# An adaLN block with attention and experts: the opening's scale columns as matrix products, plain normalised tokens as keys, and gate rows in two halves

**Profile.** The page is one execution under the profiler, slowest core; times in us unless marked ns, Lnnn a source line. Parts: engine busy times, 40 slices in busy tenths (PEclk is TensorE's granted clock), DMA queues, the critical chain, the costliest instruction groups (busy, mean ns, idle before and its releaser), DMA issues.

```text
span 166.0 us, 3198 instructions; the slowest of 8 cores (164.1 to 166.0 us)
## 1 busy us (share of the span) xinstructions
PE 153.6 (93%) x931; PEld 140.8 (85%) x931; DVE 97.0 (58%) x222; ACT 89.7 (54%) x159; POOL 63.9 (38%) x48
## 2 busy tenths in 40 slices
PE   6409999999999999999999998999999999999992
PEld 6307998788899898998898897999999999999981
DVE  0046183578405851077519946479999999982312
ACT  0122067747847669467759212298789965632220
POOL 1012035556999969999999501000000000000000
PEclk9965699999999999999999997899999999999999
DMA  1899999999954200079999005999999100000000
GB/s 34 143 314 310 339 328 319 338 343 320 320 196 139 124 6 0 0 254 268 267 344 333 27 0 151 246 295 333 346 330 349 52 0 0 0 4 0 0 0 32
DMA packets 8048, 29.89 MB, mean 180 GB/s; under 512 B 992, under 2 KB 1504, under 8 KB 7520
## 3 DMA queue, kind: packets, MB, share of 16 engines
q1 hardware_dynamic: 8032, 29.69, 55.8%
HBM read 29.56 MB, written 0.13 MB: 179 GB/s over the span
## 4 chain that ended last, share of the span: by engine, by line
PE 88%; DMA 6%; DVE 2%; issue 1%; SPq 0%; ACT 0%; POOLq 0%; DVEq 0%
PE bank L1155 7%; PE bank L1156 7%; PE bank L1164 7%; DMA wmod_scale_a<-scale_a 6%; PE bank L1197 5%; PE bank L937 5%; PE bank L953 4%; PE bank L1004 4%; PE bank L1005 4%; PE bank L1011 4%; PE bank L902 4%; PE bank L985 4%; PE bank L904 4%; PE bank L903 4%; PE bank L1027 3%; PE bank L1177 3%
## 5 line engine op out<-in xcount | busy, mean ns | idle before, releaser
L667 DVE TENSOR_TENSOR gu_lo<-gu,we_hi 128x768 fp32r<-128x768 f32 x24 | 26.1, 1098 | 0.0
L522 ACT ACTIVATE we_hi<-gu 128x768 fp32r<-128x768 f32 x32 | 25.3, 846 | 0.0
L1155 PE MATMUL bank<-we_hi,h_hi 128*128 128x384 f32 x64 | 23.8, 372 | 0.0
L1156 PE MATMUL bank<-gu_lo,h_hi 128*128 128x384 f32 x64 | 21.7, 339 | 0.0
L861 DVE SCALAR_TENSOR_TENSOR hidden<-bank,kept,silu_g 128x96 f32<-128x96 f32 x64 | 15.8, 314 | 7.7 <-PE bank L1164 6.3
L386 POOL TENSOR_TENSOR probs<-probs,row_inv 128x512 f32<-128x512 f32 x16 | 16.5, 1046 | 4.3 <-DVE row_inv L689 4.1
L1164 PE MATMUL bank<-we_hi,h_lo 128*128 128x384 f32 x64 | 16.5, 338 | 0.0
L693 DVE TENSOR_TENSOR pt_lo<-bank,pt_hi 128x512 fp32r<-128x512 f32 x16 | 10.8, 688 | 7.8 <-ACT pt_hi L485 7.8
L477 ACT ACTIVATE probs<-bank,neg_max 128x512 f32<-128x512 f32 x16 | 11.0, 688 | 7.0 <-DVE neg_max L684 7.0
L408 POOL TENSOR_TENSOR gu_lo<-gu,we_hi 128x768 fp32r<-128x768 f32 x8 | 14.6, 1846 | 0.0
L902 PE MATMUL bank<-h_hi,qk_hi 128*128 128x512 f32 x32 | 13.8, 430 | 0.0
(11 more groups left out here) (127 smaller groups left out, 338.2 us busy)
## 6 DMA issues: line engine op xcount, KB each, us to landing
gu<-experts SPq DMA_DIRECT2D x16, 768.0 KB, 13.3
down<-experts SPq DMA_DIRECT2D x16, 384.0 KB, 13.7
wqk<-wqk SPq DMA_DIRECT2D x8, 512.0 KB, 10.8
wvo<-wvo SPq DMA_DIRECT2D x4, 1024.0 KB, 10.0
wmod_b<-wmod SPq DMA_DIRECT2D x1, 768.0 KB, 9.1
x_rest<-x SPq DMA_DIRECT2D x1, 384.0 KB, 10.0
wmod_scale_a<-scale_a SPq DMA_DIRECT2D x1, 256.0 KB, 9.4
wmod_shift_a<-wmod SPq DMA_DIRECT2D x1, 256.0 KB, 9.7
```

Of the source, the lines that this page charges most:

```text
L522: nc.scalar.activation(we_hi[n % EARLY][:, part, :], gu[n % PLACES][:, part, :], ACT.Copy).then_inc(we_hi_done[part], 1)
L667: nc.vector.tensor_tensor(gu_lo[n % PLACES][:, part, :], gu[n % PLACES][:, part, :], we_hi[n % EARLY][:, part, :].bitcast(F32), ALU.subtra ...
L1155: nc.tensor.matmul(bank_cols, h2_hi[:, c, :], we_hi[n % EARLY][:, part, cols], start=(c == 0), stop=False)
L1156: nc.tensor.matmul(bank_cols, h2_hi[:, c, :], gu_lo[n % PLACES][:, part, cols], start=False, stop=False)
```

**Old kernel.**

| what | value |
| --- | --- |
| time, median of 3 runs | 168.37 us (167.2 to 168.76) |
| the profiled execution's own time | 167.68 us |
| its span, slowest core (cores 164.1 to 166.0) | 166.0 us |
| PE busy | 153.6 us, 93% |
| DVE / ACT / POOL busy | 97.0 / 89.7 / 63.9 us |
| granted PE clock, 8 to 10 us | 0.90 |
| granted PE clock, 10 to 18 us | 0.50 |
| granted PE clock, 18 to 20 us | 0.54 |
| granted PE clock, 20 to 95 us | 1.00 |
| granted PE clock, 95 to 105 us | 0.84 |
| PE busy, 6 to 12 us | 0.08 us |

**Task.**

```python
mod = (silu(c) @ wmod).reshape(2, 6, 1, 256)      # c: 2 x 256, wmod: 256 x 1536
sa, ca, ga, sb, cb, gb = (mod[:, i] for i in range(6))
ga = (2 * (ga >= 0) - 1) * max(abs(ga), 0.25)     # gb the same
h = layernorm(x) * (1 + ca) + sa                  # x: 2 x 512 x 256
q, k, v = heads(h @ Wqkv.T)                       # 16 heads of 128
x = x + ga * (softmax(q @ k.T * 128 ** -0.5) @ v) @ Wout.T
h = layernorm(x) * (1 + cb) + sb
w, sel = softmax_top8(h @ gate_w)                 # 8 of 64 experts of width 96
x = x + gb * sum(w[e] * (silu(h @ gate_proj[e]) * (h @ up_proj[e])) @ down_proj[e])
```

**Modification.** The keys are the normalised tokens without scale and shift: the scale goes into the query_key result as it is copied from PSUM, and the shift, which adds the same amount to all scores of a query, is left out of the keys. The scale columns are matrix products like the shift columns, both with 64 columns of the moving tile (before: 2). The broadcast row is gone. cond and the scale weights are loaded from ScalarE's queue, the other tokens in two parts, and the key weights' order is changed. Column products stand ahead of the own tokens' transposes, three warm products behind them. The first gate rows move behind the first group's score products; one half of the second gate rows moves ahead of the second norm's transposes. Declarations are left out.

```diff
@@ -44,7 +44,8 @@
 SHIFT_A, SCALE_A, GATE_A, SHIFT_B, SCALE_B, GATE_B = range(MODS)
 ALL_HEADS = range(GH)
 EARLY_HEADS, LATE_HEADS = ALL_HEADS[:3], ALL_HEADS[3:]
-WARM = 10
+WARM, WARM_QUERY = 12, 3
+COL = 64
 
 
 def build_program():
@@ -342,21 +341,19 @@
             def load_wmod(dst, first, last, loaded):
                 sp.dma_start(dst.rearrange("p m c d -> p m (c d)"), wmod_in[first:last + 1].rearrange("m p n -> p m n")).then_inc(loaded, 16)
 
-            sp.dma_start(cond_row[:], cond_row_in.broadcast_to([P, DIM])).then_inc(cond_row_loaded, 16)
             sp.dma_start(x_own[:], x_in[:, 0:DIM]).then_inc(x_own_loaded, 16)
-            sp.dma_start(wmod_scale_a[:].rearrange("p c d -> p (c d)"), scale_a_in).then_inc(wmod_scale_loaded, 16)
-            sp.dma_start(x_rest[:].rearrange("p t d -> p (t d)"), x_in[:, DIM:KT * DIM]).then_inc(x_rest_loaded, 16)
-            sp.dma_start(cond[:], cond_in).then_inc(cond_loaded, 16)
             load_wmod(wmod_shift_a[:], SHIFT_A, SHIFT_A, wmod_shift_loaded)
+            sp.dma_start(x_rest[:, 0:KT - 2, :].rearrange("p t d -> p (t d)"),
+                         x_in[:, DIM:(KT - 1) * DIM]).then_inc(x_mid_loaded, 16)
+            sp.dma_start(x_rest[:, KT - 2, :], x_in[:, (KT - 1) * DIM:KT * DIM]).then_inc(x_last_loaded, 16)
+            load_wqk(0)
+            load_wqk(1)
             sp.dma_start(wmod_gate_a[:].rearrange("p c d -> p (c d)"), wmod_in[GATE_A]).then_inc(wmod_gate_loaded, 16)
-            load_wq(0)
-            load_wk(0)
-            load_wqk(1)
             sp.dma_start(router_w[:].rearrange("p c e -> p (c e)"), router_in).then_inc(router_loaded, 16)
             load_wvo(0)
+            load_wqk(2)
             load_wvo(1)
             load_experts(0)
-            load_wqk(2)
             load_experts(1)
             load_wqk(3)
             for n in range(2, EARLY):
@@ -422,11 +419,8 @@
                                     pattern=[[-1, P]], channel_multiplier=1).then_inc(ident_ready, 1)
             pool.wait_ge(half_ready, 1)
             layernorm_rstd(0, 1, 1)
-            layernorm_rstd(1, KT, 2)
-
-            pool.wait_ge(h_done, 2)
-            pool.wait_ge(h_hi_done, 1)
-            nc.gpsimd.tensor_tensor(h_lo[:, 1, :], h[:, 1, :], h_hi[:, 1, :].bitcast(F32), ALU.subtract).then_inc(h_lo_pool_done, 1)
+            layernorm_rstd(1, KT - 1, 2)
+            layernorm_rstd(KT - 1, KT, 3)
             pool.wait_ge(xn_hi_done, 1)
             nc.gpsimd.tensor_tensor(xn_lo[:], xn[:], xn_hi[:].bitcast(F32), ALU.subtract).then_inc(xn_lo_done, 1)
             for j in range(GH):
@@ -466,7 +460,8 @@
                     act.wait_ge(s_ready, GH * (g - 1))
                 for c in range(DC):
                     act.wait_ge(qk_ready, DC * g + c + 1)
-                    nc.scalar.activation(qk_hi[g % 2][:, c, :], wide_bank[c][:], ACT.Copy).then_inc(qk_hi_done, 1)
+                    nc.scalar.activation(qk_hi[g % 2][:, c, :], wide_bank[c][:], ACT.Identity,
+                                         scale=cols_a[:, DC + c, 0:1]).then_inc(qk_hi_done, 1)
 
             def exponent(g, j):
                 col = g * GH + j
@@ -529,26 +524,27 @@
                 nc.scalar.activation(down_hi[n % EARLY][:], down[n][:], ACT.Copy).then_inc(down_hi_done, 1)
 
 
-            act.wait_ge(cond_row_loaded, 16)
-            nc.scalar.activation(silu_row[:], cond_row[:], ACT.Silu).then_inc(silu_row_done, 1)
+            act.dma_start(cond[:], cond_in).then_inc(cond_loaded, 16)
+            act.dma_start(wmod_scale_a[:].rearrange("p m c d -> p m (c d)"),
+                          wmod_in[SCALE_A:SCALE_A + 1].rearrange("m p n -> p m n")).then_inc(wmod_scale_loaded, 16)
+
+            act.wait_ge(zeros_ready, 1)
+            nc.scalar.activation(probe[:, 0:1], h_own[:, 0, 0:1], ACT.Silu)
             act.wait_ge(cond_loaded, 16)
             for c in range(DC):
                 last = nc.scalar.activation(silu_c[:, c, :], cond[:, c:c + 1].broadcast_to([P, P]), ACT.Silu)
             last.then_inc(silu_c_done, 1)
+            nc.scalar.activation(probe[:, 1:2], cond[:, 0:1], ACT.Exp)
 
 
             act.wait_ge(cols_a_done, 2)
             act.wait_ge(xt_own_ready, 2)
-            nc.scalar.activation(h_own[:, 1, :], bank[3][:, 0:P], ACT.Identity, scale=cols_a[:, DC + 1:DC + 2],
-                                 bias=cols_a[:, 1:2]).then_inc(h_own_act_done, 1)
+            nc.scalar.activation(h_own[:, 1, :], bank[3][:, 0:P], ACT.Identity, scale=cols_a[:, DC + 1, 0:1],
+                                 bias=cols_a[:, 1, 0:1]).then_inc(h_own_act_done, 1)
             q_copy(0)
-            for c in (1, 0):
+            for c in range(DC):
                 act.wait_ge(xt_ready, c + 1)
-                if c == 0:
-
-                    act.wait_ge(h_done, 1)
-                nc.scalar.activation(h_hi[:, c, :], bank[c][:], ACT.Identity, scale=cols_a[:, DC + c:DC + c + 1],
-                                     bias=cols_a[:, c:c + 1]).then_inc(h_hi_done, 1)
+                nc.scalar.activation(keys_hi[:, c, :], bank[c][:], ACT.Copy).then_inc(keys_hi_done, 1)
 
 
             qk_high(0)
@@ -672,11 +663,15 @@
                 nc.vector.tensor_tensor(down_lo[n][:], down[n][:], down_hi[n % EARLY][:].bitcast(F32),
                                         ALU.subtract).then_inc(late_down_lo_done, 1)
 
+            def column_view():
+                return head_bank[:, 0:2 * DC * COL].rearrange("p (m r) -> p m r", r=COL)[:, :, 0:2]
+
             def qk_low(g):
                 for c in range(DC):
                     dve.wait_ge(qk_hi_done, DC * g + c + 1)
-                    nc.vector.tensor_tensor(qk_lo[g % 2][:, c, :], wide_bank[c][:], qk_hi[g % 2][:, c, :].bitcast(F32),
-                                            ALU.subtract).then_inc(qk_lo_done, 1)
+                    nc.vector.scalar_tensor_tensor(out=qk_lo[g % 2][:, c, :], in0=wide_bank[c][:], scalar=cols_a[:, DC + c, 0:1],
+                                                   in1=qk_hi[g % 2][:, c, :].bitcast(F32), op0=ALU.mult,
+                                                   op1=ALU.subtract).then_inc(qk_lo_done, 1)
 
             def maximum(g, j):
                 col = g * GH + j
@@ -742,36 +737,29 @@
             token_stats(0, 1, own)
             token_variance(0, 1, 1)
 
-            dve.wait_ge(silu_row_done, 1)
-            dve.wait_ge(wmod_scale_loaded, 16)
-            scale_column(0)
-            scale_column(1)
             normalise(0, 1, 1, own, own_norm)
-            dve.wait_ge(scale_a_summed, DC)
-            nc.vector.tensor_scalar(cols_a[:, DC:2 * DC], cols_a[:, DC:2 * DC], 1.0, None, ALU.add).then_inc(cols_a_done, 1)
-            dve.wait_ge(x_rest_loaded, 16)
-            token_stats(1, KT, rest)
-            token_variance(1, KT, 2)
-
-            dve.wait_ge(shift_a_ready, 1)
-            nc.vector.tensor_copy(cols_a[:, 0:DC], head_bank[:, 0:2 * DC].rearrange("p (c r) -> p c r", r=2)[:, :, 0]).then_inc(cols_a_done, 1)
+            dve.wait_ge(x_mid_loaded, 16)
+            token_stats(1, KT - 1, rest)
+            token_variance(1, KT - 1, 2)
+
+            dve.wait_ge(cols_a_ready, 2)
+            both = column_view()
+            nc.vector.tensor_copy(cols_a[:, 0:DC, :], both[:, 0:DC, :]).then_inc(cols_a_done, 1)
+            nc.vector.tensor_scalar(cols_a[:, DC:2 * DC, :], both[:, DC:2 * DC, :], 1.0, None, ALU.add).then_inc(cols_a_done, 1)
 
             dve.wait_ge(xt_own_ready, 1)
             dve.wait_ge(cols_a_done, 2)
-            nc.vector.tensor_scalar(h_own[:, 0, :], bank[2][:, 0:P], cols_a[:, DC:DC + 1], cols_a[:, 0:1],
+            nc.vector.tensor_scalar(h_own[:, 0, :], bank[2][:, 0:P], cols_a[:, DC, 0:1], cols_a[:, 0, 0:1],
                                     ALU.mult, ALU.add).then_inc(h_own_dve_done, 1)
-            normalise(1, KT, 2, rest, own_norm)
+            dve.wait_ge(x_last_loaded, 16)
+            token_stats(KT - 1, KT, rest)
+            token_variance(KT - 1, KT, 3)
+            normalise(1, KT - 1, 2, rest, own_norm)
+            normalise(KT - 1, KT, 3, rest, own_norm)
 
             for c in range(DC):
-                dve.wait_ge(xt_ready, c + 1)
-                if c == 1:
-
-                    dve.wait_ge(h_hi_done, 1)
-                nc.vector.tensor_scalar(h[:, c, :], bank[c][:], cols_a[:, DC + c:DC + c + 1], cols_a[:, c:c + 1],
-                                        ALU.mult, ALU.add).then_inc(h_done, 1)
-            dve.wait_ge(h_done, 1)
-            dve.wait_ge(h_hi_done, 2)
-            nc.vector.tensor_tensor(h_lo[:, 0, :], h[:, 0, :], h_hi[:, 0, :].bitcast(F32), ALU.subtract).then_inc(h_lo_dve_done, 1)
+                dve.wait_ge(keys_hi_done, c + 1)
+                nc.vector.tensor_tensor(keys_lo[:, c, :], bank[c][:], keys_hi[:, c, :].bitcast(F32), ALU.subtract).then_inc(keys_lo_done, 1)
 
 
             qk_low(0)
@@ -813,12 +801,12 @@
 
             dve.wait_ge(o_done, HG)
             token_stats(KT, KT + 1, lambda t: out_bank[:, 0:DIM])
```

(86 more changed lines are left out.)

**Predicted.** TensorE was taken to bound the kernel nearly everywhere; net opening -1.4 us, earlier table load 0.3 us, second norm -0.7 us and another 0.6 us from the clock gave -3.0 us, so 165.4 us, range 163.5 to 167.4.

**Effect.** The edit saved 3.9% of the run time.

The changed kernel took 161.7 us (median of 4, 160.35 to 161.87) against 167.89 us for the kernel before: ratio 0.961, interval 0.954 to 0.969, a gain of 6.2 us by the medians. The prediction of 165.4 us (163.5 to 167.4) had the direction and half of the size. Some executions of these kernels fell into a slower state; the ratios here leave those out, so a ratio can differ a little from the quotient of two medians.

What follows compares the result with a forecast made beforehand.

Steps and rivals of the forecast that it cites:

- The start of the opening's useful work: Opening: column passes run near 10 us, before the own tokens are transposed; the query product starts about 1.7 us sooner.
- The clock's part in the opening: Opening: the clock rises sooner, during the first query product, worth up to half of 3.10 - 1.79 = 1.3 us.
- The gate rows moved behind the scores: Opening: gate rows, 1.92 us at half clock, come back after the fourth score product at full clock, about 1.0 us.
- the earlier load of the exponential's table: Exponential table load, earlier than before: gives some 0.3 us.
- The second norm: Second norm's gate product, 1.91 us after the transposes, ahead of the first expert product: two gains, 0.7 and 0.6 us.
- Moving one half of the gate rows into the wait: Second norm: half of the gate product moves into the wait for the normalised tokens, -0.7 us.
- a higher clock from wider columns: Second norm: wider columns keep the clock higher, another 0.6 us gained.
- The slower case that the prediction named: Opening: cond's activation again at 12.68 us, all sixteen column passes, 3.7 us, ahead of the query product: about 170 us.

**Why the prediction was wrong.**

**The main cause of the gain is that the opening's loads land earlier, and most of that is one load that is gone: the broadcast row.** With that row put back alone, unused, the changed kernel took 165.57 us instead of 161.7 (4.1 us by the ratios to the kernel before); with all opening loads as before it took 166.79 us (5.4 us). The second cause is the 64-wide column products at the second norm with the half of the gate rows moved: put into the kernel before by themselves they gave 1.7 us. The two add up to 7.1 us, against the 6.5 that the ratio of 0.961 stands for. The intervals of the three ratios are 0.5 to 1.2 us to either side, so for the rest of the change no gain can be told from none.

The start of the opening's useful work was forecast wrong, and this is the step that failed. The prediction let the column passes run near 10 us, once cond and the scale weights stood first on a second queue, and the query product start 1.7 us sooner. On the slowest core the passes ran from 8.06 us, and the query product started 3.8 us sooner (16.98 to 13.21), the first scores 4.6 us sooner (24.95 to 20.34). The 1.9 us between 10 and 8.06 are nearly all of the 2.1 us that the query product came sooner than forecast. The prediction priced the new queue and order, and put no price on the broadcast row that the change takes out: with the row put back alone, and cond and the scale weights still first on the second queue, the passes ran from 11.14 us. The trace of the kernel before had a warning, DMA share and GB/s being the last two numbers:

```profile
4.00:6.00 2.00, 2.00 (x10) 1.78 (x9) 0.00 (x0) 0.00 (x0) 0.00 (x0) 1.00 0.91 69
```

The DMA engines were busy for 0.91 of the stretch from 4 to 6 us and moved only 69 GB/s (26 to 79 on the eight cores), where they moved 361 from 10 to 12 us. Engines that are busy and move little have something slow in hand. It is a hint and no proof: in the changed kernel the same stretch still has 0.74 and 105 GB/s on the slowest core. Own tokens were used at 9.50 us behind the row and at 3.72 us without it.

The clock's part in the opening was right for the slowest core and missed for most others. The prediction had the clock rise sooner, during the query product, worth up to half of 1.3 us. On the slowest core it did: the granted clock was 0.50 from 12 to 14 us and 0.79 from 14 to 16, and the product went from 3.10 to 2.52 us in the chain of waits. On six of the eight cores the clock never fell at all, which was not foreseen: TensorE was idle for up to 1.6 us there, and for 4.8 to 6.7 us before the change. But the time is the slowest core's, and cores 4 and 5 still fell. With two warm products instead of twelve (products that only keep TensorE busy until the data is there), so that every core went slow, the kernel took 162.19 us instead of 161.7, a difference inside the measurement's width. The Trainium skill, TensorE: Matmul & The Clock Gate, section Part 1: The HAM clock gate, has the array at 1.2 GHz when idle and at 2.4 GHz after sustained work. The passes of this opening agree: with the opening loads as before, eight took 1.94 us after a wait of 4.89 us, and 1.08 us once more warm products had cut the wait to 0.54 us.

The gate rows moved behind the scores: right. Priced at 1.0 us at full speed, they took 0.86 us there. The 0.3 us for the earlier load of the exponential's table could not be told apart. 4.6 us at the first scores less 0.86 us is 3.7, and 4.0 us were left at the second norm, so it is about 0.3 us at most. TensorE's idle time of 0.26 us between 26 and 34 us, which the changed kernel does not have, fits it, but no run shows that it was the table.

The second norm: the sum was near, 1.3 us of gain forecast and 1.8 us in the traces (1.7 us for that part alone), but it was divided wrongly. Moving one half of the gate rows into the wait was to bring 0.7 us by itself, and a higher clock from wider columns 0.6 us. With the half moved and the columns left 2 wide, the kernel took 167.64 us against 167.92, ratio 0.998 (0.995 to 1.002): five of eight cores still fell to half speed for 3.4 us, the slowest among them. With the wide columns as well, the clock stayed at 1.00 on all eight and the whole 1.7 us came. The width itself is nearly free: 16 passes of 64 columns took 1.89 us, of 2 columns 1.84.

The slower case that the prediction named, cond as late as before with sixteen column passes behind it, was put at about 170 us and did not come about. With all opening loads as before, cond's activation ran at 10.89 us and not at 12.68, the sixteen passes stood ahead of the query product, and this started at 16.79 us, about where it did before. The kernel took 166.8 us, so late loads took the opening's gain away and made nothing slower. The half-speed gate rows, 1.92 us, were gone from the path.

What stays open: why the broadcast row is slow, and how the other 1.3 us of the loads divides between the second queue and the places of cond and of the scale, shift and gate weights.

**What to carry to other kernels.**

Ahead of pricing a change of load order, look at the first loads' stretch for a high DMA share with few GB/s: what sits in the queue there can delay all that is behind it, in other queues too, and a small load may be the dear one. Take it out alone and measure. A short gap of TensorE is worth filling, and the narrow products next to it worth widening: here the wider product cost 0.05 us and decided whether the slowest core ran the next stage at full speed. And where one core in eight is unlucky, a gain on the other cores isn't in the time.

**What the hardware showed beyond what was expected.**

- A 128 KB load that reads the same 1 KB of memory for each of 128 partitions took 6.6 us from issue to landing as the first of its queue (6.4 to 7.4 on the eight cores); own tokens, as many bytes and also first, took 2.6 us (2.2 to 3.3). With all opening loads on one queue the row took 3.5 to 6.7 us. From 4 to 8 us, with the row in, the engines of the slowest core were 0.62 to 0.71 busy and moved 31 to 34 GB/s, and a 1 KB load on another queue needed 6.8 us instead of 2.7. That the shared source address is the reason is only argued: all eight cores load such a row at the same time, and no run separates the two.
- The granted clock can read 1.00 while TensorE works at half speed: with two warm products, eight column passes took 1.94 us and the record said 1.00 on all cores; in the changed kernel they took 1.00 to 1.08 us on six cores with the same reading. The kernel before shows it on its core 2: transposes of 0.66 us at a granted 1.00, against 0.39 us in the changed kernel. The Trainium skill, TensorE: Matmul & The Clock Gate, section Seeing it yourself, warns that the clock's trace events have been unreliable; the durations here bear it out, and the duration of a known pass is the surer reading.
- How long TensorE waited does not tell by itself whether the clock falls. In the changed kernel core 4 fell after a wait of 1.22 us and core 0 did not after 1.33 us; with the broadcast row put back alone, core 0 ran its first eight column passes in 1.08 us after a wait of 2.64 us, where core 5 of the changed kernel needed 1.94 us after 2.19.
- With 2-wide products back to back TensorE shows as fully busy (16 passes in 1.84 us), and yet the clock falls behind them: on all eight cores with a wait of 0.76 us, on five of eight with one of 0.22 us. Behind 64-wide ones, with the same 0.22 us, it stayed at 1.00 on all eight from 98 to 110 us, and the first expert products bear it out (0.41 us each, where they took up to 0.88).
